# Routed experts: a loop by pairs of units turned into a pipeline by units

### What does this kernel compute?

```python
def _layernorm(x, axis=-1, eps=1e-05): ...
def _L0_xattn_ref(x_q, x_k, x_v, attn_mask, Wq, bq, Wk, bk, Wv, bv, Wo, bo, n_heads):  # dh = 32
    Q, K, V = (projections of x_q, x_k, x_v, plus biases, split into 16 heads)
    scores = jnp.einsum('bhqd,bhkd->bhqk', Q, K) * scale
    scores = jnp.where(attn_mask[:, None, :, :], -jnp.inf, scores)
    A = jax.nn.softmax(scores, axis=-1)
    out = jnp.einsum('bhqk,bhkd->bhqd', A, V)
    return jnp.einsum('btd,od->bto', out, Wo) + bo

def _expert(xf, w1, w3, w2):
    return jax.nn.silu(xf @ w1) * (xf @ w3) @ w2

def _L0_ffn_ref(x, ...):                 # E = 8 routed experts, 2 shared, D = 512, H = 256
    xf = x.reshape(T, D)                 # T = 2048
    logits = xf @ router_w + router_b
    topk_vals, topk_idx = jax.lax.top_k(logits, 2)
    gates = softmax over the two chosen
    routed = jax.vmap(_expert, in_axes=(None, 0, 0, 0))(xf, routed_w1, routed_w3, routed_w2)
    routed_out = jnp.einsum('etd,te->td', routed, gates)
    shared_out = jax.vmap(_expert, ...)(xf, shared_w1, shared_w3, shared_w2).sum(axis=0)
    return routed_out + shared_out

x = x + _L0_xattn_ref(_layernorm(x), ctx_1024, ctx_1024, mask, ...)   # x (2,1024,512), ctx (2,2048,512)
x = x + _L0_ffn_ref(_layernorm(x), ...)
return x
```

### What does the change do?

The loop's body no longer takes a pair through all steps. For unit u it runs: the first two chunks of u's up products, the turn of unit u-1's gated values, the last two chunks, the turn of the rows of unit u+2, and then the down products of unit u-1. The loop has one turn less than there are pairs (the plan's table holds that number now); the first unit's up products stand ahead of it and the last units' steps behind it. ScalarE and VectorE do their steps in the matching order, and the loads of rows wait unit by unit. TensorE waits, at the loop's end, for the expert of unit 2p+4, the last whose up products the next turn of the loop runs, and ahead of the loop for that of unit 2.

```diff
+            def rows_load(p, k):
+                row = sp.value_load(unit_tab[0:1, ds(2 * p + k, 1)], min_val=0, max_val=E * REGION)
+                sp.dma_start(rows_sb[k][:], expert_in[ds(row, P), :]).then_inc(row_in[k], 16)
+
+            for k in range(2):
+                rows_load(0, k)
+            with sp.Fori(1, pairs + 1) as p:
                 for k in range(2):
-                    row = sp.value_load(unit_tab[0:1, ds(2 * p + k, 1)], min_val=0, max_val=E * REGION)
-
-                    sp.wait_ge(r_turned, BASE + 2 * p)
-                    sp.dma_start(rows_sb[k][:], expert_in[ds(row, P), :]).then_inc(row_in[k], 16)
-
-            with sp.Fori(0, pairs + 1) as p:
-                rows_load(p)
+
+                    sp.wait_ge(r_turned, 2 * p + k)
+                    rows_load(p, k)
...
             def rows_turn(p, k):
                 pe.wait_ge(row_in[k], 16 * (p + 1))
                 turn(bank[2 + k], rows_sb[k]).then_inc(r_turned, 1)
 
-            def last_expert(p):
-
-                return pe.value_load(unit_tab[0:1, ds(2 * p + (2 * UNITS_TAB + 1), 1)], min_val=1, max_val=E)
+            def words_of(p, k):
+
+                return pe.value_load(unit_tab[0:1, ds(2 * p + (UNITS_TAB + k), 1)], min_val=0, max_val=(RING - 1) * WEXP)
+
+            def expert_of(p, k):
+
+                return pe.value_load(unit_tab[0:1, ds(2 * p + (2 * UNITS_TAB + k), 1)], min_val=1, max_val=E)
+
+            def units_up(k, at, chunks):
+                for c in chunks:
+                    for i, j in PRODUCTS:
+                        ins = nc.tensor.matmul(bank[k], row_part[k][i][:, c * P:(c + 1) * P],
+                                               big_r[:, ds(at + (ring_at[j] + c * 2 * F), 2 * F)],
+                                               start=c == 0 and (i, j) == PRODUCTS[0], stop=c == DC - 1 and (i, j) == PRODUCTS[-1])
+                if DC - 1 in chunks:
+                    ins.then_inc(r_up, 1)
+
+            def units_turn(p, k):
+                pe.wait_ge(r_g, 2 * p + k + 1)
+                turn(p_ps[k], gated[k], FC).then_inc(r_gturned, 1)
+
+            def units_down(p, k, at):
+                pe.wait_ge(r_gt, 2 * p + k + 1)
+
+                pe.wait_ge(r_y, BASE + 2 * p)
+                for f in range(FC):
+                    for i, j in PRODUCTS:
+                        ins = nc.tensor.matmul(down_bank[k][:], gated_part[k][i][:, f * P:(f + 1) * P],
+                                               big_r[:, ds(at + (ring_at[j] + W13 + f * D), D)],
+                                               start=f == 0 and (i, j) == PRODUCTS[0], stop=f == FC - 1 and (i, j) == PRODUCTS[-1])
+                ins.then_inc(r_down, 1)
+
+            def unit(p, k, at, before_p, before_at):
+
+                pe.wait_ge(rt_ok, 2 * p + k + 1)
+                units_up(k, at, range(0, 2))
+                units_turn(before_p, 1 - k)
+                units_up(k, at, range(2, DC))
+                rows_turn(p + 1, k)
+                units_down(before_p, 1 - k, before_at)
 
             for k in range(2):
                 rows_turn(0, k)
             pe.wait_ge(e0_parts, 1)
-            wait_apart(pe, e_parts, last_expert(0), pe_waited)
-            with pe.Fori(0, pairs) as p:
-                at = []
-                for k in range(2):
-                    at.append(pe.value_load(unit_tab[0:1, ds(2 * p + (UNITS_TAB + k), 1)], min_val=0, max_val=(RING - 1) * WEXP))
-                    pe.wait_ge(rt_ok, 2 * p + k + 1)
-                    for c in range(DC):
-                        for i, j in PRODUCTS:
-                            ins = nc.tensor.matmul(bank[k], row_part[k][i][:, c * P:(c + 1) * P],
-                                                   big_r[:, ds(at[k] + (ring_at[j] + c * 2 * F), 2 * F)],
-                                                   start=c == 0 and (i, j) == PRODUCTS[0], stop=c == DC - 1 and (i, j) == PRODUCTS[-1])
-                    ins.then_inc(r_up, 1)
-                next_expert = last_expert(p + 1)
-
-                def units_turn(k):
-                    pe.wait_ge(r_g, 2 * p + k + 1)
-                    turn(p_ps[k], gated[k], FC).then_inc(r_gturned, 1)
-
-                units_turn(0)
-                for k in range(2):
-                    rows_turn(p + 1, k)
-                units_turn(1)
-                for k in range(2):
-                    pe.wait_ge(r_gt, 2 * p + k + 1)
-
-                    pe.wait_ge(r_y, BASE + 2 * p)
-                    for f in range(FC):
-                        for i, j in PRODUCTS:
-                            ins = nc.tensor.matmul(down_bank[k][:], gated_part[k][i][:, f * P:(f + 1) * P],
-                                                   big_r[:, ds(at[k] + (ring_at[j] + W13 + f * D), D)],
-                                                   start=f == 0 and (i, j) == PRODUCTS[0], stop=f == FC - 1 and (i, j) == PRODUCTS[-1])
-                    ins.then_inc(r_down, 1)
-
-                wait_apart(pe, e_parts, next_expert, pe_waited)
+            wait_apart(pe, e_parts, expert_of(0, 0), pe_waited)
+            pe.wait_ge(rt_ok, 1)
+            units_up(0, words_of(0, 0), range(DC))
+            rows_turn(1, 0)
+            wait_apart(pe, e_parts, expert_of(0, 2), pe_waited)
+            with pe.Fori(0, last) as p:
+                at = [words_of(p, k) for k in range(3)]
+                unit(p, 1, at[1], p, at[0])
+                unit(p + 1, 0, at[2], p, at[1])
+
+                wait_apart(pe, e_parts, expert_of(p, 4), pe_waited)
+            at = [words_of(last, k) for k in range(2)]
+            unit(last, 1, at[1], last, at[0])
+            units_turn(last, 1)
+            units_down(last, 1, at[1])
...
+            def up_tanh(p, k):
+                act.wait_ge(r_up, 2 * p + k + 1)
+                nc.scalar.activation(gated[k], bank[k][:, 0:F], ACT.Tanh, scale=0.5).then_inc(r_th, 1)
+
+            def units_copy(p, k):
+
+                act.wait_ge(r_gturned, 2 * p + k + 1)
+                nc.scalar.copy(gated_part[k][BIG], p_ps[k][:, 0:F]).then_inc(r_gbig, 1)
+
+            def rows_out(p, k):
+                act.wait_ge(r_y, BASE + 2 * p + k + 1)
+                act.dma_start(expert_out[ds((2 * p + k) * P, P), :], y_sb[k]).then_inc(y_out[k], 16)
+
             for k in range(2):
                 rows_copy(0, k)
-            with act.Fori(0, pairs) as p:
-                for k in range(2):
-                    act.wait_ge(r_up, 2 * p + k + 1)
-                    nc.scalar.activation(gated[k], bank[k][:, 0:F], ACT.Tanh, scale=0.5).then_inc(r_th, 1)
-
-                def units_copy(k):
-
-                    act.wait_ge(r_gturned, 2 * p + k + 1)
-                    nc.scalar.copy(gated_part[k][BIG], p_ps[k][:, 0:F]).then_inc(r_gbig, 1)
-
-                units_copy(0)
-                for k in range(2):
-                    rows_copy(p + 1, k)
-                units_copy(1)
-                for k in range(2):
-
-                    act.wait_ge(r_y, BASE + 2 * p + k + 1)
-                    act.dma_start(expert_out[ds((2 * p + k) * P, P), :], y_sb[k]).then_inc(y_out[k], 16)
+            up_tanh(0, 0)
+            rows_copy(1, 0)
+            units_copy(0, 0)
+            with act.Fori(0, last) as p:
+                for q, k in ((p, 1), (p + 1, 0)):
+                    up_tanh(q, k)
+                    rows_copy(q + 1, k)
+                    rows_out(p, 1 - k)
+                    units_copy(q, k)
+            up_tanh(last, 1)
+            rows_copy(pairs, 1)
+            rows_out(last, 0)
+            units_copy(last, 1)
+            rows_out(last, 1)
...
+            def units_gate(p, k):
+                dve.wait_ge(r_th, 2 * p + k + 1)
+                gate_units(gated[k], bank[k], Chain(dve, r_silu, 2 * p + k)).then_inc(r_g, 1)
+
+            def units_small(p, k):
+
+                dve.wait_ge(r_gbig, 2 * p + k + 1)
+                nc.vector.tensor_tensor(gated_part[k][SMALL], p_ps[k][:, 0:F], gated_part[k][BIG].bitcast(F32),
+                                        ALU.subtract).then_inc(r_gt, 1)
+
+            def units_y(p, k):
+                dve.wait_ge(r_down, BASE + 2 * p + k + 1)
+
+                dve.wait_ge(y_out[k], BASE + 16 * p)
+                nc.vector.tensor_copy(y_sb[k], down_bank[k][:]).then_inc(r_y, 1)
+
             for k in range(2):
                 rows_small(0, k)
-            with dve.Fori(0, pairs) as p:
-                for k in range(2):
-                    dve.wait_ge(r_th, 2 * p + k + 1)
-                    gate_units(gated[k], bank[k], Chain(dve, r_silu, 2 * p + k)).then_inc(r_g, 1)
-                for k in range(2):
-
-                    dve.wait_ge(r_gbig, 2 * p + k + 1)
-                    nc.vector.tensor_tensor(gated_part[k][SMALL], p_ps[k][:, 0:F], gated_part[k][BIG].bitcast(F32),
-                                            ALU.subtract).then_inc(r_gt, 1)
-                    rows_small(p + 1, k)
-                for k in range(2):
```

(47 more changed lines are left out.)

### What did one profiled run look like?

One profiled execution on the slowest core, in us unless ns is written; L12 is line 12 of the kernel. 1 busy time (PEld: TensorE's weight loads), 2 busy tenths in 40 slices (PEclk: granted clock), 3 DMA queues, 4 the chain that ended last, 5 costly groups with the idle time before them and its releaser, 6 DMA issues.

```text
span 789.3 us, 16047 instructions
## 1 busy us (share of the span) xinstructions
PE 718.3 (91%) x4790; PEld 576.0 (73%) x4791; DVE 465.5 (59%) x1490; ACT 255.9 (32%) x804; POOL 273.2 (35%) x329
## 2 busy tenths in 40 slices
PE   0889999988799999999987899999999989999996
PEld 0558888755668888888865577777777767888884
DVE  6455776753355566666635644445444475777775
ACT  0035566541036555666610212222222230000000
POOL 5132334421212244433215689619000052222221
PEclk9989999988989999999999999999999999999998
DMA  9550111210051011104017256535323313222332
GB/s 342 166 189 16 42 41 41 74 64 31 18 172 32 16 43 42 40 28 148 28 35 263 81 168 205 186 107 172 93 93 94 105 58 104 80 80 92 93 94 66
DMA packets 39494, 75.77 MB, mean 96 GB/s; under 512 B 7633, under 2 KB 13777, under 8 KB 38929
## 3 DMA queue, kind: packets, MB, share of 16 engines
q1 hardware_dynamic: 26688, 40.27, 15.9%
q0 software_dynamic: 7568, 25.43, 9.8%
q10 hardware_dynamic: 5184, 9.44, 3.2%
HBM read 48.65 MB, written 26.48 MB: 95 GB/s over the span
## 4 chain that ended last, share of the span: by engine, by line
PE 79%; DVE 10%; issue 4%; ACT 4%; DMA 2%; SPq 1%; POOL 0%; DVEq 0%; POOLq 0%; ACTq 0%
PE s_ps L907 13%; PE s_ps L943 10%; PE o_ps L839 10%; PE m_ps L777 8%; PE s_ps L770 7%; PE o_ps L960 5%; PE p_ps L829 5%; PE m_ps L927 4%; PE s_ps L801 3%; PE o_ps L927 3%; PE m_ps L705 3%; PE s_ps L860 2%; PE m_ps L813 2%; PE p_ps L705 2%; ACT probs L1005 1%
## 5 line engine op out<-in xcount | busy, mean ns | idle before, releaser
L907 PE MATMUL s_ps<-big_r,q_r 128*128 x432 | 103.5, 395 | 1.1 <-DVE q_r L1378 1.1
L839 PE MATMUL o_ps<-bias_v,p_sb 128*128 128x96 f32 (+2 forms) x768 | 102.5, 278 | 1.8 <-ACT p_sb L1009 1.8
L839 PEld LDWEIGHTS o_ps<-bias_v,p_sb 128*128 128x128 f32 x768 | 95.8, 195 | 8.8 <-issue 3.8
L907 PEld LDWEIGHTS s_ps<-big_r,q_r 128*128 128x128 f32 x432 | 79.8, 188 | 23.1 <-issue 7.0
L1005 ACT ACTIVATE probs<-probs,neg_max 128x128 f32<-128x128 f32 (+1 forms) x192 | 81.4, 429 | 44.5 <-DVE neg_max L1211 44.5
L1009 ACT COPY p_sb<-p_ps 128x512 f32<-128x512 f32 x96 | 54.5, 583 | 113.6 <-PE p_ps L829 113.4
L943 PE MATMUL s_ps<-big_r,q_r 128*128 128x512 f32 x336 | 81.8, 400 | 2.6 <-DVE big_r L1307 1.9
L943 PEld LDWEIGHTS s_ps<-big_r,q_r 128*128 128x128 f32 x336 | 63.2, 191 | 16.6 <-DVE big_r L1307 2.7
L636 POOL DMA_INDIRECT expert_in<-h_sb,slot_u x32 | 33.9, 1061 | 114.0 <-DVE slot_u L1263 108.3
L777 PE MATMUL m_ps<-big,o_t 128*128 128x512 f32 x128 | 64.5, 642 | 2.8 <-ACT o_t L996 2.8
L770 PE MATMUL s_ps<-x_t,big 128*128 128x128 f32 x512 | 62.4, 278 | 2.0 <-ACT x_t L993 2.0
(11 more groups left out here) (214 smaller groups left out, 1328.9 us busy)
## 6 DMA issues: line engine op xcount, KB each, us to landing
expert_out<-probs ACTq DMA_DIRECT2D x36, 256.0 KB, 2.0
big<-in_L_ffn_routed_w_dram SPq DMA_DIRECT2D x12, 512.0 KB, 7.7
big<-in_L_ffn_routed_w_dram POOLq DMA_DIRECT2D x12, 512.0 KB, 5.6
x_sb<-expert_in SPq DMA_DIRECT2D x19, 256.0 KB, 2.6
xn<-expert_in SPq DMA_DIRECT2D x19, 256.0 KB, 2.8
x_sb<-in_x_dram SPq DMA_DIRECT2D x17, 256.0 KB, 2.6
big<-in_mask_BxSxS_bk_dram SPq DMA_DIRECT2D x4, 1024.0 KB, 9.4
out_dram<-acc SPq DMA_DIRECT2D x16, 256.0 KB, 2.0
```

The lines of the kernel that those rows point to most:

```text
L839: ins = nc.tensor.matmul(o_ps[:, h * DH:h * DH + cols], p_sb[n % 2][:, k * P:(k + 1) * P], vals[width][:, tile_k * D + h * DH:tile_k * D + ...
L907: ins = nc.tensor.matmul(bank[k], row_part[k][i][:, c * P:(c + 1) * P], big_r[:, ds(at[k] + (ring_at[j] + c * 2 * F), 2 * F)], start=c == ...
```

### What were the times without the change?

| what | value |
|---|---|
| median of 3 runs | 789.89 us (786.34 to 791.8) |
| the profiled execution | 791.05 us, span 789.3 us |
| PE busy | 718.3 us (91% of the span) |
| DVE, POOL, ACT busy | 465.5, 273.2, 255.9 us |
| the routed loop's stretch, 446.0 to 635.7 us | PE busy 183.57 of 189.70 us, granted clock 1.00 |
| up products (L907) | 432 matmuls, 103.5 us busy |
| down products (L927) | 216 matmuls, 57.2 us busy |
| idle of PE ahead of the gated turns (L705, on VectorE's L1088) | 5.3 us in 18 times |

### What was predicted before the run?

The prediction took TensorE to bound the stretch, at 10.47 us a pair. 17 loop turns at 9.9 us save 9.7 us, less 0.5 for filling and draining: net about 9 us, so 781 us, range 775 to 788.

### Faster or slower?

The edit cost 5.7% of the run time.

| | before | after |
|---|---|---|
| median | 790.01 us (786.34 to 791.8, 4 runs) | 836.38 us (831.63 to 837.85, 4 runs) |
| span of the profiled execution | 789.3 us | 836.1 us |
| first up product to first shared product behind the experts | 446.19 to 635.86: 189.7 us | 441.88 to 680.76: 238.9 us |

The kernel became slower by the ratio 1.057 (95% interval 1.052 to 1.062), 46 us. The routed stretch alone grew by 49.2 us. The stage ahead of it, which the change doesn't touch, ended 4.3 us earlier in this execution, and what follows took 1.9 us more.

What follows compares the result with a forecast made beforehand.

Steps and rivals of the forecast that it cites:

- Both of TensorE's waits in a pair: In the routed experts, TensorE's idling before the second gated turn (0.53 us) and down products (0.22) goes: 0.75 us a pair.
- Entering the turns, and three table values read at the edge instead of one: In the new loop, four unstalled turn entries a pair and three edge reads instead of one cost an estimated 0.2 us together.
- A loop turn of 9.9 us: In the expert loop, 10.47 - 0.75 + 0.2 = 9.9 us a turn; 17 turns save 9.7 us.
- Filling and draining the pipeline: Around the loop, costs 0.5 us more than the pair replaced, mostly the last unit's exposed gate, turn and split.
- The case left open: At the wait near 459, if unit 4 is expert 2's, TensorE stands some 5 us; kernel about 786 us.
- strongest way to end slower: Stall for unit 4's expert plus reads and turn entries costing 0.8 us a turn: about 796 us; slower by over 1%, 0.05.

### Why was the prediction wrong?

I predicted 781 us, a gain of 9; the kernel took 836.38 us against 790.01, a loss of 46. The main cause is where the new loop reads its table: at the loop's edge TensorE's sequencer makes four reads of 0.75 us, with only a wait and a branch between them, hands out no matmul for 3.7 us, and TensorE, whose queued work covers about 1.3 us of that, stands for 2.4 us at 16 of the 17 edges; and in 14 of the 17 turns its clock is low for a while after the hole. With the same order of steps and the same four reads spread among the products the kernel took 782.32 us against 788.94 before.

- **Both of TensorE's waits in a pair, for the gate and for the split, were to go: 0.75 us.** Right. In the changed kernel no turn and no down product of the loop waits for VectorE. The 0.75 us are the idle time of the weight loads (the matmuls themselves idled 0.29 us of it); with the holes gone a turn in the steady state was 0.85 us shorter than a pair before.
- **Entering the turns, and three table values read at the edge instead of one, were put at 0.2 us together.** This is the step that failed. It has two errors. It counted three reads, while the read of the next expert, which the old loop made in mid-pair, had moved to the edge as well: four. And it priced a read as a small thing, because the old timeline shows a gap of only 0.33 us at the edge with one read in it. That gap was what was left of a read after the queue had hidden the rest; the reads after the first have nothing to hide behind. Their price is about 0.75 us each: with one of the four taken away the hole went from 2.38 to about 1.64 us. The old kernel with its three reads in a row had gaps of 2.1 to 2.2 us and took 825.78 us; there two reads more cost 1.84 us, as the third one's load took about 0.27 us longer. The Trainium skill, "Perfetto Trace Analysis", section "Sequencer Loop", says that a sequencer pushes engine instructions into a queue and executes control instructions itself. The trace agrees: the reads stand among the sequencer's records, 3.7 us from the first to the next up product.
- **The clock was not in the sum at all.** This failed too: the clock's part is 1.21 us a turn. The granted clock was 1.00 through the whole loop before, and I took it as given. Behind the 2.4 us holes the unit took 6.29 us at a mean granted clock of 0.73, where it takes 4.70 at 1.00. With dummy products between the reads the hole in useful work stayed, the clock stayed at 1.00, and a turn took 1.21 us less (11.90 instead of 13.11). The Trainium skill, "TensorE: Matmul & The Clock Gate", "Part 1: The HAM clock gate", says that the clock is halved after idling and given back by activity. The trace agrees in its weight loads, 338 ns at most against 186 at least, and in that the dummy products kept the clock up; but behind two of the sixteen 2.4 us holes the clock stayed at 1.00.
- **A loop turn of 9.9 us.** That holds once the reads are spread: 9.62 us in the steady state, 9.80 in the mean of the 17 turns. So the turn entries cost no more than I had put on them.
- **Filling and draining the pipeline was put at 0.5 us.** Too small. With the reads spread, the steps outside the 17 turns took 3.36 us ahead (444.36 to 447.72) and 10.34 behind (614.26 to 624.60), 13.7 together, where one pair and the step to the shared products took 10.47 + 1.21 = 11.7 before: 2.0 us more. The exposed wait for the last unit's gate, turn and split, 2.38 us, is more than all of it. The shared products behind it then ran 2.4 us longer (64 loads in 9.64 us at clock 0.73, against 7.22 at 1.00), as they did, by 1.6 to 2.5 us, in every run that ends the experts this way. So of 17 x (10.47 - 9.80) = 11.4 us gained in the loop about 7 remain, close to the 6.6 measured.
- **The case left open: unit 4 may be expert 2's, whose parts come late, and TensorE then stands some 5 us.** It isn't: at that edge of the kernel with the reads spread (457.70) the loads stand for 0.16 us only. Two edges later they stood for 1.56 us, once, until GpSimd had split the next expert's parts at 476.87 (by the order of its steps, expert 3's).

The loss adds up from the timelines, per loop turn: -0.67 for the pipeline (10.47 to 9.80), +1.21 for the clock, +2.10 for the holes (11.90 - 9.80), which is 2.64, the difference of 13.11 and 10.47. (11.90 us is the mean turn with the dummy products, which keep the clock up and leave the edge as long as it was.) Times 17 that is 44.9 us; 4.3 more lie ahead of and behind the loop, and together they are the 49.2 us of the stretch. The "strongest way to end slower" in the prediction named the table reads, but put 0.8 us a turn on them together with the turn entries; the reads and the clock behind them cost 3.3 us a turn.

### What carries over to other kernels?

In this kernel a value that TensorE's sequencer reads from memory costs next to nothing while the engine has queued work, and its full 0.75 us once the queue is empty. So read one at a time, each behind a stretch of products, and never several in a row at a loop's edge; a rewrite of a loop should be checked for reads that moved, not only for the order of the work. A small gap in the profile of the old loop is the part of a cost that showed, and is no price for more of the same. Where TensorE's clock is full in every slice, ask of each new gap whether it still will be.

### What did the runs show of the hardware that was not expected?

- A table read by TensorE's sequencer takes 0.75 us in a row of reads: 0.30 us for the load itself, the rest in register work (about 0.15 us a piece) and the steps between. Some loads took 0.57 to 0.58 us, the third one in the old order with its reads in a row among them; what makes them so is open.
- One read in four decided over two costs. With three reads at the edge, holes of 1.61 to 1.66 us left the clock at 1.00. In the old order with its reads in a row, holes of 2.10 to 2.31 us did so too ahead of 16 of the 18 pairs; the first two pairs, behind gaps of 2.73 and 2.21 us, were slow. With the 2.37 to 2.44 us holes of the new loop 14 of 16 turns had a slow stretch (13.4 us from hole to hole), and two had none (552.92 to 564.80, 11.88 us, and the one from 658.80). The slow stretch moved within the turn from one to the next: behind the holes from 564.80 to 645.38 the first six up loads took 2.21, 2.03, 1.82, 1.64, 1.46, 1.26 and 1.22 us one after the other, while the six behind the turned blocks went from 1.47 to 2.26 us. What makes the clock fall in one case and not in the next was not settled here.
- A wait for an expert's parts at the edge costs more than the wait: GpSimd ended at 476.87, the sequencer passed the wait at 476.9, and the next up load came at 478.38, because the branch and a table read (its load from 477.5) followed behind the wait with an empty queue.
